# A paired scan, held GpSimd work and moved ScalarE copies in a four-layer recurrent kernel

### What does this kernel compute?

```python
x = x + L0(x, cond)                     # a gate per sequence and channel
x = x + L1(x, cond)                     # shared SwiGLU + 8 GELU experts, top 2 of 8
# L2: LSTM
A = x_t @ Wx + b + h @ Wh
i, f, o, g = sig(A[:, :D]), sig(A[:, D:2*D]), sig(A[:, 2*D:3*D]), tanh(A[:, 3*D:])
c = f * c + i * g
h = o * tanh(c)
x = x + h
# L3: leaky scan, z_t is the x of layer 2
gate = sig(s @ Ws.T + z_t @ Wz.T + b)
s = tanh(s * (1 - alpha) + gate * z_t)
x = x + s
```

### What was edited?

The scan's matmuls take the high and the low part of s side by side in one tile (`s_both`), as the LSTM already does, and VectorE adds the two PSUM halves. The two elementwise operations that made the scan's argument become one `tensor_tensor_scan` over pairs, with one addition on GpSimd ahead of it. The scan's place in the lists of TensorE, VectorE and ScalarE moves. GpSimd's wide operations wait for the low part of h. ScalarE makes the high part of z, and does the copies of the biases behind the tanh of i, g and f. The x1 of layer 0 is made four steps earlier, the power is done in two halves, and the pieces are distributed anew.

```diff
 PIECES = {
...
-    0: [("up", 0, 0), ("up", 0, 1), ("up", 0, 2), ("up", 0, 3)],
-    2: [("up", 1, 0), ("up", 1, 1)],
-    3: [("up", 1, 2), ("up", 1, 3), ("up", 2, 0)],
-    4: [("up", 2, 1), ("down", 0, 0)],
+    -1: [("up", 0, 0, 0)],
+    0: [("up", 0, 0, 1), ("up", 0, 1), ("up", 0, 2), ("up", 0, 3)],
+    1: [("up", 1, 0), ("up", 1, 1, 0)],
+    2: [("up", 1, 1, 1), ("up", 1, 2, 0)],
+    3: [("up", 1, 2, 1), ("up", 1, 3), ("up", 2, 0), ("up", 2, 1)],
+    4: [("down", 0, 0)],
...
-X1_AT, X1_SPLIT_AT, LOGITS_AT, POW_AT, ROUTING_AT = -15, -14, -13, -10, -9
+X1_AT, X1_SPLIT_AT, LOGITS_AT, POW_AT, ROUTING_AT = -19, -15, -13, (-11, -10), -9
...
-SEED_AT = ((14, 16), (22, 23))
-Z_AFTER, SCAN_INPUTS_AFTER, Y_AFTER = PART, PART + 2, LAG + PART + 3
+SEED_AT = {("ig", 0): 16, ("fo", 0): 17, ("ig", 1): 23, ("fo", 1): 25}
+Z_AFTER, SCAN_INPUTS_AFTER, Y_AFTER = PART, LAG, LAG + PART + 3
...
@@ GpSimd
+            def behind_h(s):
+
+                if 0 <= s < T - 1:
+                    pool.wait_ge(lo_ready, s + 2)
+
+            def add_leaked(scan):
+                add = s_add[:, scan // PART % 2, scan % PART].rearrange("p b k n -> p k b n")
+                pool.wait_ge(z_ready, scan // PART + 1)
+                pool.wait_ge(leaked_ready, scan + 1)
+                pool.tensor_tensor(add[:, :, :, 1], add[:, :, :, 0], leaked[:, :, :], ALU.add).then_inc(add_ready, 1)
...
                         pool.wait_ge(x1_high, c + 1)
+                        behind_h(s)
...
@@ ScalarE
             for s in range(BEGIN, END + 1):
+                scan = s - LAG
+                gelu(s, 0)
+                next_state(scan - 1)
                 split_high(s)
-                scan = s - LAG
+                gelu(s, 1)
...
-                if 0 <= scan < T:
-                    act.wait_ge(s_done, scan + 1)
-                    act.activation(s_gate[:, :, :],
-                                   scan_ps[:, :, scan % PART * B:(scan % PART + 1) * B], ACT.Tanh,
-                                   scale=0.5 / SCALE).then_inc(s_sig, 1)
...
+                p = part_at(s, Z_AFTER)
+                if p is not None:
+                    wait(act, scan_in_done, p)
+                    act.wait_ge(z_ready, p + 1)
+                    act.activation(z_p[0][:, :, :], z_of[p % 2], ACT.Copy).then_inc(z_high, 1)
+                if 0 <= s < T:
+                    act.wait_ge(o_summed, s + 1)
...
+                if 0 <= scan < T:
+                    act.wait_ge(s_summed, scan + 1)
+                    act.activation(s_turn[:, :, :, 1].rearrange("p b k -> p k b"),
+                                   s_sums[:, :].rearrange("p (k b) -> p k b", b=B), ACT.Tanh, scale=0.5 / SCALE).then_inc(s_sig, 1)
...
@@ VectorE
-                    for to in (z_p[0][:, :, :], z[:, p % 2].rearrange("p k t b -> p k (t b)")):
-                        ins = dve.scalar_tensor_tensor(
-                            out=to, in0=h2[:, p % 2].rearrange("p k t b -> p k (t b)"), scalar=0.5,
-                            in1=x2T[:, c % 2, :, PTOK * half:PTOK * (half + 1)], op0=ALU.mult, op1=ALU.add)
-                    ins.then_inc(z_ready, 1)
+                    dve.scalar_tensor_tensor(
+                        out=z_of[p % 2], in0=h2[:, p % 2].rearrange("p k t b -> p k (t b)"), scalar=0.5,
+                        in1=x2T[:, c % 2, :, PTOK * half:PTOK * (half + 1)], op0=ALU.mult, op1=ALU.add)\
+                        .then_inc(z_ready, 1)
...
                 if 0 <= scan < T:
-                    dve.wait_ge(s_sig, scan + 1)
-                    dve.scalar_tensor_tensor(out=gated[:, :, :], in0=s_gate[:, :, :], scalar=1.0,
-                                             in1=z[:, scan // PART % 2, :, scan % PART, :], op0=ALU.add,
-                                             op1=ALU.mult).then_inc(s_gated, 1)
+                    s_at = scan % PART * B
+                    dve.wait_ge(s_done, scan + 1)
+                    dve.tensor_reduce(s_sums[:, :].rearrange("p (o b) -> p o b", b=B),
+                                      scan_ps[:, :, :, s_at:s_at + B].rearrange("p a o b -> p o b a"), AX.X, ALU.add)\
+                       .then_inc(s_summed, 1)
                 route_step(s)
-                if 0 <= scan < T:
-                    dve.wait_ge(s_gated, scan + 1)
-                    dve.wait_ge(leaked_ready, scan + 1)
-                    dve.scalar_tensor_tensor(out=s_pre[:, :, :], in0=gated[:, :, :], scalar=0.5,
-                                             in1=leaked[:, :, :], op0=ALU.mult, op1=ALU.add).then_inc(s_pre_done, 1)
...
                     dve.scalar_tensor_tensor(out=h_now, in0=o, scalar=1.0, in1=tc, op0=ALU.add, op1=ALU.mult)\
                        .then_inc(h2_ready, 1)
-                    if s < T - 1:
-                        dve.wait_ge(h2_ready, s + 1)
-                        dve.tensor_tensor(h_both[:, (s + 1) % 2, :, 1, :], h_now, h_both[:, (s + 1) % 2, :, 0, :],
-                                          ALU.subtract).then_inc(lo_ready, 1)
+                if 0 <= scan < T:
+                    dve.wait_ge(s_sig, scan + 1)
+                    dve.wait_ge(add_ready, scan + 1)
+                    dve.tensor_tensor_scan(out=s_links[:, :, :, :].rearrange("p b k n -> p (b k n)"),
+                                           data0=s_turn[:, :, :, :].rearrange("p b k n -> p (b k n)"),
+                                           data1=s_add[:, scan // PART % 2, scan % PART].rearrange("p b k n -> p (b k n)"),
+                                           initial=0.0, op0=ALU.mult, op1=ALU.add).then_inc(s_pre_done, 1)
+                if 0 <= s < T - 1:
+                    dve.wait_ge(h2_ready, s + 1)
+                    dve.tensor_tensor(h_both[:, (s + 1) % 2, :, 1, :], h_now, h_both[:, (s + 1) % 2, :, 0, :],
+                                      ALU.subtract).then_inc(lo_ready, 1)
...
@@ TensorE
-                if 0 <= scan < T:
-                    s_at = scan % PART * B
+                p = part_at(s, SCAN_INPUTS_AFTER)
+
+                def scan_low():
                     pe.wait_ge(s_hi_ready, scan + 1)
                     for o in range(KD):
                         for k in range(KD):
-                            for w in leak_p:
-                                add(scan_ps[:, o, s_at:s_at + B], w[:, k, P * o:P * (o + 1)], s_hi[:, scan % 2, k, :])
-                    pe.wait_ge(s_lo_ready, scan + 1)
-                    for o in range(KD):
-                        for k in range(KD):
-                            ins = add(scan_ps[:, o, s_at:s_at + B], leak_p[0][:, k, P * o:P * (o + 1)],
-                                      s_lo[:, scan % 2, k, :])
-                    ins.then_inc(s_done, 1)
+                            add(scan_ps[:, 0, o, s_at:s_at + B], leak_p[1][:, k, P * o:P * (o + 1)],
+                                s_both[:, scan % 2, k, 0, :])
+
+                s_at = scan % PART * B
+                pieces = fill_pieces(s)
+                if p is not None:
+                    scan_inputs(p, 0)
+                elif 0 <= scan < T:
+                    scan_low()
                 if 0 <= s < T:
+                    if p is None:
+                        fill(pieces[:1])
+                        pieces = pieces[1:]
                     pe.wait_ge(f_summed, s + 1)
                     for j in range(2, 4):
                         low_weights(fo_ps, j, FO_TILES[j])
                     for j in range(2, 4):
                         ins = high_weights(fo_ps, j, FO_TILES[j])
                     ins.then_inc(o_done, 1)
-                fill(s)
+                if p is not None:
+                    scan_inputs(p, 1)
+                    scan_low()
+                if 0 <= scan < T:
+                    pe.wait_ge(s_lo_ready, scan + 1)
+                    for o in range(KD):
+                        for k in range(KD):
+                            ins = add(scan_ps[:, :, o, s_at:s_at + B], leak_p[0][:, k, P * o:P * (o + 1)],
+                                      s_both[:, scan % 2, k])
+                    ins.then_inc(s_done, 1)
+                fill(pieces)
```

More of the change, by code:

```diff
@@ L48 @@
     -14: [("router",)],
-    0: [("up", 0, 0), ("up", 0, 1), ("up", 0, 2), ("up", 0, 3)],
-    2: [("up", 1, 0), ("up", 1, 1)],
-    3: [("up", 1, 2), ("up", 1, 3), ("up", 2, 0)],
-    4: [("up", 2, 1), ("down", 0, 0)],
[5 rows of a table added]
+    4: [("down", 0, 0)],
     5: [("down", 0, 1), ("up", 3, 0)],
     6: [("up", 3, 1), ("down", 1, 0), ("down", 1, 1)],
[L55 to L58, removed]
+    7: [("down", 2, 0), ("down", 2, 1), ("up", 4, 0), ("up", 4, 1, 0)],
+    8: [("up", 4, 1, 1), ("down", 3, 0), ("down", 3, 1)],
+    9: [("up", 5, 0), ("up", 5, 1), ("down", 4, 0)],
+    10: [("down", 4, 1), ("up", 6, 0)],
     11: [("up", 6, 1), ("down", 5, 0), ("down", 5, 1)],
@@ L65 @@
     18: [("turn",)],
-    20: [("gate", 0, 0), ("gate", 0, 1), ("gate", 0, 2)],
-    21: [("gate", 0, 3), ("gate", 0, 4), ("gate", 0, 5)],
-    22: [("gate", 0, 6), ("gate", 0, 7)],
```

(177 more changed lines are left out.)

### What does the profiler show before the change?

One profiled execution on the slowest core, in us unless ns is written; L12 is line 12 of the kernel. 1 busy time (PEld: TensorE's weight loads), 2 busy tenths in 40 slices (PEclk: granted clock), 3 DMA queues, 4 the chain that ended last, 5 costly groups with the idle time before them and its releaser, 6 DMA issues.

```text
span 1257.2 us, 80845 instructions
## 1 busy us (share of the span) xinstructions
PE 1203.2 (96%) x33316; PEld 1145.7 (91%) x33316; DVE 1130.7 (90%) x6833; ACT 758.3 (60%) x3904; POOL 384.6 (31%) x1310
## 2 busy tenths in 40 slices
PE   4799999999999999999999999999999999999974
PEld 3689999999999999999999999999999999999873
DVE  5889999999999999999999999899999999998863
ACT  3556666666666666666666666666666666665643
POOL 4113333332333333233333323233332333332222
PEclk8999999999999999999999999999999999999955
DMA  9000000000000000000000000000000000000000
GB/s 304 6 7 11 8 13 11 13 12 13 11 9 12 11 13 12 13 11 9 13 10 13 13 12 12 8 13 11 13 13 10 13 9 13 6 9 8 6 8 8
DMA packets 34770, 22.59 MB, mean 18 GB/s; under 512 B 19424, under 2 KB 33376, under 8 KB 34400
## 3 DMA queue, kind: packets, MB, share of 16 engines
q1 hardware_dynamic: 33024, 17.31, 4.8%
q10 hardware_dynamic: 1376, 0.10, 0.1%
HBM read 13.21 MB, written 4.19 MB: 14 GB/s over the span
## 4 chain that ended last, share of the span: by engine, by line
PE 90%; DVE 5%; issue 2%; ACT 1%; POOL 1%; DMA 0%; ACTq 0%; POOLq 0%; DVEq 0%
PE fo_ps L815 20%; PE up_ps L815 20%; PE ig_ps L815 19%; PE tok_ps L815 17%; PE scan_ps L815 14%; DVE gate_sums L742 1%; DVE moe_sum L639 1%; DVE gated L769 1%; PE tok_ps L902 1%; DVE s_pre L776 0%; DVE parts L759 0%; ACT cell_gates L486 0%; DMA router_bias<-router_b_dram 0%; DVE h_both L784 0%; DVE hid_lo L664 0%
## 5 line engine op out<-in xcount | busy, mean ns | idle before, releaser
L429 POOL TENSOR_TENSOR s_lo<-s_hist,s_hi 128x16 f16<-128x16 f32 x511 | 128.1, 251 | 779.3 <-ACT s_hist L503 777.3
L486 ACT ACTIVATE cell_gates<-gate_sums 128x48 f32<-128x48 f32 x512 | 124.3, 243 | 245.2 <-DVE gate_sums L742 243.6
L815 PE MATMUL fo_ps<-h_both,Wh_lo 128*128 128x8 f16 x4096 | 251.7, 167 | 15.5 <-DVE h_both L784 12.9
L815 PE MATMUL fo_ps<-h_both,Wh_hi 128*128 128x16 f16 x4096 | 250.5, 169 | 0.0
L742 DVE TENSOR_REDUCE gate_sums<-fo_ps 128x16 f32<-128x32 f32 x1024 | 189.1, 185 | 50.8 <-PE fo_ps L815 46.0
L815 PEld LDWEIGHTS fo_ps<-h_both,Wh_lo 128*128 128x128 f16 x4096 | 185.3, 96 | 51.7 <-DVE h_both L784 17.3
L495 ACT ACTIVATE cell_gates<-gate_sums 128x16 f32<-128x16 f32 x512 | 110.5, 216 | 147.6 <-DVE gate_sums L742 147.6
L815 PE MATMUL up_ps<-x_hi,W1e_hi 128*128 128x128 f16 x1024 | 194.7, 221 | 2.1 <-DVE hid_hi L653 1.7
L815 PE MATMUL up_ps<-x_lo,W1e_hi 128*128 128x128 f16 x1024 | 194.5, 220 | 0.0
L815 PE MATMUL up_ps<-x_hi,W1e_lo 128*128 128x128 f16 x1024 | 194.5, 220 | 0.0
L815 PE MATMUL ig_ps<-h_both,Wh_hi 128*128 128x16 f16 x4096 | 176.6, 169 | 0.0
(11 more groups left out here) (170 smaller groups left out, 4519.7 us busy)
## 6 DMA issues: line engine op xcount, KB each, us to landing
x_in<-x_dram SPq DMA_DIRECT2D x32, 128.0 KB, 2.6
out_dram<-y SPq DMA_DIRECT2D x64, 64.0 KB, 2.1
W1e_sb<-W1e_dram SPq DMA_DIRECT2D x4, 512.0 KB, 8.8
W2e_sb<-W2e_dram SPq DMA_DIRECT2D x4, 512.0 KB, 8.9
w_sb<-w_dram SPq DMA_DIRECT2D x3, 512.0 KB, 6.6
Wx_sb<-Wx_dram SPq DMA_DIRECT2D x1, 1024.0 KB, 10.0
Wh_sb<-Wh_dram SPq DMA_DIRECT2D x1, 1024.0 KB, 11.2
gateW<-L_W_dram SPq DMA_DIRECT2D x2, 256.0 KB, 3.4
```

The source lines that it names most:

```text
L429: pool.tensor_tensor(s_lo[:, (scan + 1) % 2], was, s_hi[:, (scan + 1) % 2], ALU.subtract)\
L486: act.activation(now[:, 0:3 * HB], gate_sums[:, s % 2, 0:3 * HB], ACT.Tanh, scale=0.5 / SCALE)\
L815: return mm(to, w, a, start=start, stop=True, skip_group_check=True)
```

### What were the times without the change?

| | before |
|---|---|
| median of three runs | 1258.63 us |
| the profiled execution's own time | 1258.99 us |
| its span in the profile | 1257.2 us |
| granted TensorE clock, mean | 0.964 of full |
| PE (TensorE matmul) busy | 1203.2 us, 96%, 33316 instructions |
| PEld (weight load) busy | 1145.7 us, 91% |
| DVE (VectorE) busy | 1130.7 us, 90%, 6833 instructions |
| ACT (ScalarE) busy | 758.3 us, 60%, 3904 instructions |
| POOL (GpSimd) busy | 384.6 us, 31%, 1310 instructions |
| chain that ended last | PE 90%, DVE 5%, issue 2%, ACT 1%, POOL 1% |

### Faster or slower?

Change in run time: +2.9%.

The changed kernel takes 1295.09 us (median of four runs, 1294.48 to 1296.71) against 1258.48 us: a ratio of 1.029, 95% interval 1.0273 to 1.0308. It is 37 us slower; 18 us faster had been forecast.

The account below looks back on a forecast made before the run. TensorE's instruction stream and the LSTM's h-to-h loop were taken as nearly equal limits. Of TensorE's 51 us, 25 us could be kept down to the loop and some 18 us was expected, other terms nothing: 1240 us, between 1220 and 1264.

Parts of the forecast that it names:

- Four of twelve scan matmuls go, 0.10 us of TensorE per step: Scan on TensorE: both parts of s in one 16-column matmul save 0.10 us per step, 51 us if TensorE alone counted.
- This saving can be kept only down to the loop, 2.24 us; about 18 us of it: LSTM loop, tanh of c to tanh of c: keeps about 0.05 of 2.29 us per step, 25 us; some 18 expected.
- GpSimd's held work and the moved bias copies should take some delays out; they are small and count for nothing: GpSimd's wide work held until h is out, bias copies ahead of tanh of o: fewer single-step delays, nothing beyond 18 us.
- The strongest way to the other side: VectorE's scan operation between h and its low part: up to 0.08 us lost per step, about 1274 us; slower 0.22 overall.
- no slack: Low part of h: starts 0.30 us after h, TensorE needs it 0.25 us later, so any delay would lengthen the loop.

### Why was the prediction wrong?

The forecast was 1240 us, from 1220 to 1264, and the kernel took 1295.09 us.

**The main cause.** In two steps of every 16 the reordered work of GpSimd and ScalarE got ahead of the LSTM's loop (a step runs from one write of h to the next, and steps are counted 0 to 15 within a chunk): step 15 went from 2.29 to 2.81 us and step 0 from 2.44 to 3.07 us. GpSimd, held until the low part of h was out, then did the output addition (0.54 us) and half of the power (1.01 us) before the scan's low part. TensorE waited 0.93 us at the scan's last matmuls, with its dense pieces behind them, and VectorE at the scan's sum, with h behind it. In step 0 ScalarE's bias copy (0.58 us) and copy of z stood together ahead of the tanh of o. Shown by single edits to the changed kernel: the power put behind the scan's low part, all else kept, gave 1270.47 us, 24.6 us back; the one bias copy made a step earlier gave 1281.87 us, 13.2 us back. Both together gave only 1271.44 us, since the routing's first operation then waited for the later power ahead of h; with the routing a step later as well the kernel took 1256.51 us, against 1257.67 us for the kernel before it. All of the slowdown is taken back by these three moves.

**Four of twelve scan matmuls go, 0.10 us of TensorE per step.** Right: 2048 matmuls went, and four with 16 columns took 0.10 us like four with 8.

**This saving can be kept only down to the loop, 2.24 us; about 18 us of it.** The bound was right: with the jams in place or taken out, the shortest steps take 2.25 us. The size was too large. With all three moves made, first to last h takes 1164.1 us against 1173.1 us, 9.0 us less. In the kernel before only three steps of 16 stood well above the loop, 2.44 us in steps 0 and 10 and 2.35 us in step 3. At their start TensorE took up the h of the step before 0.35 to 0.44 us after it was written, against 0.23 to 0.29 us in the other steps. These three came down to 2.26, 2.31 and 2.25 us; the other thirteen, within 0.06 us of the loop already, gained nothing (29.53 us in sum before, 29.63 us after). Whether the paired matmuls or the new spread of the pieces brought the three down is not shown.

**GpSimd's held work and the moved bias copies should take some delays out; they are small and count for nothing.** This is the step that failed: the term put at nothing was a cost of 1.14 us in two steps of every 16. It took the moves for relief, and did not follow what comes behind each held operation in the lists; the power, of which the change moves one half into the step of the held addition, does not come up in it. Before, the power did not delay the scan's low part, which came 0.45 us after h (425.84 us), as in other steps:

```profile
424.57 1.64 POOL L424 TENSOR_TENSOR exp_neg<-euler,neg_logits 128x8 f32<-128x8 f32 x1
426.29 0.22 POOL L429 TENSOR_TENSOR s_lo<-s_hist,s_hi 128x16 f16<-128x16 f32 x1
```

The jam could have been read from the profile before. Addition (0.45 us) and half of the power (0.84 us, an estimate: half of the 1.68 us of the whole) make 1.29 us, while from the end of h's low part (600.90 us) to the end of gate o's matmuls (601.78 us, where the pieces start), behind which the change puts the scan's last matmuls, there are 0.88 us. The bias copies were not free either: beside the jam in step 0, with the power already moved, one bias copy put into step 15 took that step from 2.28 to 2.32 us.

**The strongest way to the other side: the scan operation between h and its low part, up to 0.08 us in each step.** It cost far less. The operation takes 0.22 us but starts 0.18 us after h, in the gap in which the low part waited anyway; in the step at 600 us the low part starts 0.31 us after h instead of 0.30. That TensorE takes the low part 0.25 us after its start was read as "no slack", but before these matmuls it was busy with those of h's high part, twelve of them from 600.67 to 600.98 us:

```profile
600.67 0.26 PE L815 MATMUL fo_ps<-h_both,Wh_lo 128*128 128x8 f16 x4
600.78 0.34 PE L815 MATMUL ig_ps<-h_both,Wh_lo 128*128 128x8 f16 x8
```

From the first of the twelve to the first matmul with the low part it is 0.31 us before and 0.32 us after, in the mean over steps 64 to 447: some 0.01 us per step. In step 15 the scan operation did wait, and the low part came 0.53 us after h, but TensorE was at its pieces until 0.70 us after h. The sign of this rival came true by another mechanism, in two steps of 16 and not in all.

**The hold itself** cannot simply be dropped. Without it, and with the power where the change puts it, the kernel took 1300.29 us: step 15 fell to 2.24 us, but wide GpSimd work ran into the cell operation, whose mean rose from 178 to 231 ns, and the other 14 steps lost 1.09 us.

**Not settled:** the first h comes 6.5 us later than before (5.1 us with all three moves), and the tail is 1.9 us longer. VectorE's operation that waits for the DMA of the routing bias starts at 9.12 instead of 7.12 us, but that does not explain it: with all three moves it starts at 7.85 us, and the first h still comes at 65.7 us. For other causes (x1 four steps ahead, the pieces, the split power) nothing was tried.

The Trainium skill, page "TensorE: Matmul & The Clock Gate", section "Architectural detail: the array is 16× 32×32, not 1× 128×128", calls the queues of ScalarE and VectorE strictly first in, first out. The trace agrees: h, whose tanh had started at 441.10 us and taken 0.20, was written at 441.89, right behind the scan's sum at 441.79.

### What carries over to other kernels?

When an operation is held back by a new wait, list what stands behind it on its engine, and on each engine that waits for those: in-order lists pass a delay on to work that had nothing to do with it. Sum the held work by the rows of the profile, in the one step where most of it meets, not in the mean step; here jams in two steps of 16 outweighed what the others gained. A saving on the busiest engine is worth only the distance to the next loop, so take that distance from the steps one by one before forecasting from a mean.

### What did the runs show of the hardware that was not expected?

Half of the power is not half as long: 128x8 elements took 1.68 us in the mean, 128x4 took 1.04, so the two halves together take 0.40 us more than the whole (GpSimd's groups before and after; busy us, mean ns):

```profile
L424 POOL TENSOR_TENSOR exp_neg<-euler,neg_logits 128x8 f32<-128x8 f32 x32 | 53.8, 1682 | 6.6 <-DVE neg_logits L734 6.6
...
L446 POOL TENSOR_TENSOR exp_neg<-euler,neg_logits 128x4 f32<-128x4 f32 x64 | 66.4, 1038 | 7.0 <-DVE neg_logits L772 7.0
```

In the changed kernel without the hold, a GpSimd operation of 0.55 us more than doubled a VectorE operation of 128x16 elements that began inside it (0.37 instead of 0.17 us).
